# Moving work out of the gaps between the stages of a gated cross-attention and mixture-of-experts layer on one core

## Chip, cores and metric

One core of a Trainium2 chip runs the whole layer in one launch. The metric is the device time in microseconds (us) from the start to the end of that launch; lower is better. Engines are named as in the profile: PE (TensorE matmul), PEld (its weight load), DVE (VectorE), ACT (ScalarE), POOL (GpSimd), SP (SyncE); SPq, ACTq and POOLq are DMA issues on those engines' queues.

## What is computed

128 batches of 64 tokens with width 128 go through a gated cross-attention (16 heads of 8) and a gated mixture of experts (8 experts, the best 2 for each token, plus one shared expert):

```python
xn = layernorm(x)
q, k, v = xn @ Wq.T + bq, ctx @ Wk.T + bk, ctx @ Wv.T + bv
scores = where(pad == 0, -1e9, q @ k.T / sqrt(8)) + src_mask
x = x + tanh(g_xattn) * (softmax(scores) @ v @ Wo.T + bo)
h = layernorm(x)
p, i = top_k(softmax(h @ router_w + router_b), 2);  p = p / sum(p)
moe = sum_e combine[e] * (gelu((h @ w1[e] + b1[e]) * gate[e]) @ w2[e] + b2[e])
shared = (gelu((h @ sw1 + sb1) * sgate) @ sw2 + sb2) * sigmoid(shared_weight)
x = x + tanh(g_ffn) * (layernorm(moe + shared) * ln_g + ln_b)
```

## The kernel before

8192 tokens are cut into 64 tiles of 128 tokens (two batches each); four tiles are a quad, so there are 16 quads. Three stages follow each other, each a block of its own with a barrier of all engines at its end.

**Attention** (`attention`, L177 on). Every engine runs a hand-written software pipeline over tiles: `step(j)` walks eight tiles, `n` is the tile, `u` its place in the quad, `q` the quad. In one tile PE does, in this order: the output projection of tile n-3 (`project_out`, L430), the scores of tile n (`scores`, L371 and the mask matmul L376), a small piece for another quad (`feed_a`), the row sums and values of tile n-2 (`values`, L415 and L422), the transpose of the row maxima of tile n (`turn_maxima`, L385), the transposes of the probabilities of tile n-1 (`turn`, L406), another piece (`feed_b`: L462, L468, L474 or L481) and the subtraction of the maxima inside PSUM (`subtract`, L393). Between L376 and L385, DVE reduces the maxima (L549) and splits them into a high and a low part (L554, L559). ACT copies the turned maxima out of PSUM (`mT`, L911), which `subtract` needs, and then the two halves of the turned probabilities (`PT`, L916), which `values` of the next tile needs; then it takes the exponential (L872).

Behind the attention of a quad comes its routing: `norms`, `xn2` (the second layer norm on ACT, L891), logits, top 2 (`route_a`), prefix counts (`positions`), row numbers (`route_b`, whose L704 writes `slots`). POOL then writes each token's normed row into two expert lists in DRAM, with eight indirect DMAs for each quad (L171, called by `scatter`, L946). `xn2` has two buffers, so L891 of quad q waits until the scatters of quad q-2 have landed (`scattered`). A turned copy of the same rows, `xn2T`, stays on the chip for the shared expert.

**Experts** (`experts`, L967 on). At its start the first weights are fetched by ACT's queue (L1132), the second ones too (L1134, in pieces of 512 bytes for each expert and chunk), POOL fills the rows that pad each expert's list (L1282 to L1287), DVE scales the shared expert's constants (L1160 to L1163), builds the table of which expert and which rows each step of 256 rows takes (`table`, L1174 to L1204), scales the biases (L1209, L1211) and splits the first weights into two parts (L68 and L70, eight times). SP then writes the pads behind each list (L1052, eight, each at an address read from `ends`) and behind the last list (L1056, three), waits for all of them and for the scatters, and loads the first rows. In the loop each step of PE is: first layer of step t+1 (L76 to L78), transposes of the rows of step t+2 (L1088), reading the number of the expert into a register, second layer of step t (L1110). There are 68 steps.

**Combine** (`combine`, L1310 on). Eight groups of eight tiles. PE computes the shared expert for all 16 quads (`hidden`, L1362; `shared`, L1371), ACT its gelu (L1496); DVE adds expert results and shared result (`share`, L1391), normalises and adds x; the result is stored.

The order in all of it is that of the code; no scheduler stands between.

Of the kernel before, what the change touches and what calls it, by code (L numbers as in the profile page):

```python
# [26 lines left out]
P = 128  # L27
D = 128
# [5 lines left out]
E = 8  # L34
F = 512
FS = 256
QT = 4
# [3 lines left out]
SL = 256  # L41
NEG = -1.0e9
# [99 lines left out]
def shared_memory(nc, ctx, NT):  # L142
# [10 lines left out]
    m.slots = sb("slots", [P, 2, QT, 2], I32)  # L153
    m.scattered = [sem(f"scattered{i}") for i in range(2)]
# [6 lines left out]
    m.shared_in = sem("shared_in")  # L161
    m.pairs = [ctx.enter_context(nc.psum_tensor(f"pair{i}", [P, 1024], F32)) for i in range(4)]
# [12 lines left out]
def attention(nc, a, NT, lists, m):  # L175
# [6 lines left out]
    with ExitStack() as ctx:  # L182
# [120 lines left out]
        def _(sp):  # L303
# [36 lines left out]
            for i, n in enumerate(("ln_g", "ln_b")):  # L340
                sp.dma_start(m.ln_row[:, i, :], a[n].unsqueeze(0).broadcast_to([P, D])).then_inc(m.shared_in, 16)

# [8 lines left out]
        def _(pe):  # L351
# [133 lines left out]
            def step(j):  # L485
                for v in range(2 * QT):
# [31 lines left out]
        def _(ve):  # L518
# [225 lines left out]

            def norms_and_routes(*which):
# [61 lines left out]
            def step(j):  # L807
                for v in range(2 * QT):
# [25 lines left out]
                    between(7, *place)  # L834

# [5 lines left out]
        def _(ac):  # L841
# [4 lines left out]
            ac.wait_ge(setup_pool, 5)  # L846

# [16 lines left out]
            def step(j):  # L864
                for v in range(2 * QT):
# [47 lines left out]
                    if exists(n - 1, NT):  # L913
                        for h in range(2):
                            need(ac, turned, n - 1, per=2, k=h + 1)
                            ac.activation(PT[:, (u - 1) % 2, h * 512:(h + 1) * 512], pt_ps[h][:, :], ACT.Copy)\  # L916
                                .then_inc(PT_ready, 1)
# [16 lines left out]
        def _(po):  # L934
# [7 lines left out]
            po.wait_ge(setup_dve, 9)  # L942

# [6 lines left out]
            def step(j):  # L950
                for v in range(2 * QT):
# [3 lines left out]
                    if u == 2 and exists(q - 3, NQ):  # L955
                        scatter(n, q - 3, 1 - par, range(0, 3))
                    if u == 3 and exists(q - 3, NQ):
                        scatter(n, q - 3, 1 - par, range(3, 6))
                    if u == 0 and exists(q - 4, NQ):
# [6 lines left out]
def experts(nc, a, NT, REGION, lists, results, m):  # L966
# [7 lines left out]
    FC = F // P  # L974
    HB = FC * SL // 512
    T = steps_listed(NT)
    cst, gates, count, banks = m.cst, m.gates, m.count, m.banks
    sw2, scols, sb2_row, shared_in = m.sw2, m.scols, m.sb2_row, m.shared_in
    with ExitStack() as ctx:
        sb, sem = tools(nc, ctx)  # L980
        w1 = sb("w1", [P, E, 2, F])
        w2 = sb("w2", [P, E, FC, D])
        gate_c = sb("gate_c", [P, FC, E])
        b1g_c = sb("b1g_c", [P, FC, E])
        b2_row = sb("b2_row", [P, E, D])

        pad_rows = sb("pad_rows", [P, E + 1, 2, ROW])
# [18 lines left out]

        h_ps, y_ps, t_ps = [banks[0:2], banks[2:4]], banks[4:6], banks[6:8]

        biases_in, w2_in = sem("biases_in"), sem("w2_in")
        w1_in = [sem(f"w1_in{i}") for i in range(2)]  # L1010
        shared_scaled, biases_ready = sem("shared_scaled"), sem("biases_ready")
        plan_step, pads_ready, pads_in, table_ready = (sem(n) for n in ("plan_step", "pads_ready", "pads_in", "table_ready"))
# [8 lines left out]
        SHARED_IN = 16 * 7  # L1021
# [18 lines left out]

        block = ctx.enter_context(nc.Block())

        @block.sync
        def _(sp):
            sp.dma_start(gate_c[:, :, :], a["gate"]).then_inc(biases_in, 16)
            sp.dma_start(b1g_c[:, :, :], a["b1"]).then_inc(biases_in, 16)
            sp.dma_start(b2_row[:, :, 0:D], a["b2"].unsqueeze(0).broadcast_to([P, E, D])).then_inc(biases_in, 16)
            sp.wait_ge(table_ready, 1)
            sp.wait_ge(pads_ready, 2)
            for e in range(E):  # L1050
# [508 lines left out]
```

## Time and profile before

| what | value |
|---|---|
| time, median of 3 runs | 844.17 us (842.84 to 847.23) |
| the profiled execution, its own time | 840.96 us |
| its span, first to last instruction | 839.1 us |
| busy: PE, PEld | 687.0 us (82%), 536.9 us (64%) |
| busy: DVE, ACT, POOL | 621.1 us (74%), 523.4 us (62%), 280.6 us (33%) |
| mean granted clock of TensorE | 0.939 of full speed |
| the chain that ended last | DVE 7%, PE 2%, issue 2% of the span |

The whole-span shares are means over three stages with different limits. The slices of the page show the stages: PE is 90% busy or more up to about 420 us, then there is a stretch of 80 us in which its tenths read 8, 4, 1, 0, 4, and from 500 to 740 us it is at 9 again. "Idle before, releaser" in a row is the time for which an engine stood still just ahead of an instruction, and what it was waiting for.

### The profile page before, as it was taken

The numbers are of one execution on the slowest core, as the hardware profiler recorded it, in microseconds if no ns is written. First come the engines' busy times: TensorE is split into PE (matmuls) and PEld (weight loads), VectorE is DVE, ScalarE is ACT, GpSimd is POOL, SyncE is SP. The second block draws the span as 40 slices with busy tenths as digits, with TensorE's granted clock in tenths as the row PEclk, the third lists the DMA queues.
The fourth block names the chain that finished last, engine by engine and source line by source line (L and its number), as shares of the span: only waits on it lengthen the run. The fifth ranks groups of instructions, "written<-read, shape, count | busy, mean of one in ns | idle before, by whom it ended". The sixth has DMA issues, their size and how long they took to land. (4 is left out here: it accounts for less than half of the span.)

```text
span 839.1 us, 25065 instructions
## 1 busy us (share of the span) xinstructions
PE 687.0 (82%) x8074; PEld 536.9 (64%) x8075; DVE 621.1 (74%) x2328; ACT 523.4 (62%) x1115; POOL 280.6 (33%) x293
## 2 busy tenths in 40 slices
PE   1789999999999999999841049999999999969870
PEld 0366666666666666666530039899999999956650
DVE  5477888888888888888671838766666666628998
ACT  1567778777777777777521025566666666638983
POOL 2000022233322223323256305655555555530000
PEclk9999999999999999999975569999999999989995
DMA  4111102222211122310111842222222222244552
GB/s 122 38 39 39 52 28 71 59 77 77 75 49 56 59 75 77 88 34 34 37 52 60 259 71 64 72 75 76 76 76 76 75 76 75 75 114 116 160 151 90
DMA packets 75728, 64.59 MB, mean 77 GB/s; under 512 B 8320, under 2 KB 62848, under 8 KB 75648
## 3 DMA queue, kind: packets, MB, share of 16 engines
q1 hardware_dynamic: 54448, 33.50, 16.1%
q0 software_dynamic: 8448, 17.45, 6.5%
q10 hardware_dynamic: 12752, 12.58, 4.6%
q8 instruction: 49, 0.80, 0.4%
q14 instruction: 31, 0.25, 0.1%
HBM read 36.22 MB, written 23.09 MB: 71 GB/s over the span
## 5 line engine op out<-in xcount | busy, mean ns | idle before, releaser
L171 POOL DMA_INDIRECT expert_lists<-xn,slots x128 | 124.5, 973 | 331.3 <-PE pair L422 299.7
L1150 ACT ACTIVATE hT<-pair,b1g_c,gate_c 128x256 f32<-128x256 f32 x272 | 138.6, 563 | 92.8 <-PE pair L78 86.3
L1297 POOL DMA_INDIRECT expert_results<-y,dest x136 | 144.1, 1060 | 130.1 <-DVE y L1266 109.1
L1110 PE MATMUL pair<-w,hT 128*128 x1088 | 134.9, 277 | 0.2 <-issue 0.2
L1110 PEld LDWEIGHTS pair<-w,hT 128*128 128x128 f32 x1088 | 127.1, 192 | 3.1 <-issue 1.8
L549 DVE TENSOR_REDUCE mx<-pair 128x16 f32<-128x1024 f32 x64 | 77.9, 1217 | 15.9 <-PE pair L376 14.4
L76 PE MATMUL pair<-rT,w_now 128*128 128x256 f32 x276 | 84.2, 305 | 2.3 <-DVE rT L70 2.2
L1237 DVE CAST w_now<-w 128x1024 fp32r x71 | 50.8, 716 | 38.2 <-issue 37.1
L872 ACT ACTIVATE prob<-pair 128x1024 f32<-128x1024 f32 x64 | 65.9, 1029 | 20.7 <-PE pair L393 19.7
L78 PE MATMUL pair<-rT,w_now 128*128 128x256 f32 x276 | 78.5, 284 | 0.0
L77 PE MATMUL pair<-rT,w_now 128*128 128x256 f32 x276 | 78.4, 284 | 0.0
L916 ACT ACTIVATE PT<-pair 128x512 f32<-128x512 f32 x128 | 69.4, 594 | 10.3 <-PE pair L406 8.8
L371 PE MATMUL pair<-kbd,qg 64*64 64x256 f32 x1024 | 71.8, 397 | 0.0
L406 PE MATMUL pair<-cst,prob 128*128 128x128 f32 x512 | 66.4, 273 | 0.0
L1088 PE MATMUL pair<-cst,rows 128*128 128x128 f32 x140 | 27.3, 277 | 44.5 <-DMA rows<-expert_lists 44.5
L576 DVE SCALAR_TENSOR_TENSOR x_all<-pair,gates,x_all 128x128 f32<-128x128 f32 x64 | 22.4, 351 | 54.5 <-PE pair L430 53.6
L565 DVE RECIPROCAL rsum<-pair 128x128 f32<-128x128 f32 x64 | 60.7, 949 | 0.3 <-PE pair L422 0.3
L406 PEld LDWEIGHTS pair<-cst,prob 128*128 128x128 f32 x512 | 56.6, 141 | 0.1
L68 DVE CAST rT<-pair 128x256 fp32r<-128x256 f32 x70 | 29.6, 423 | 35.8 <-PE pair L1088 35.7
L76 PEld LDWEIGHTS pair<-rT,w_now 128*128 128x128 f32 x276 | 53.2, 193 | 3.7 <-issue 3.6
L77 PEld LDWEIGHTS pair<-rT,w_now 128*128 128x128 f32 x276 | 53.4, 193 | 0.0
L78 PEld LDWEIGHTS pair<-rT,w_now 128*128 128x128 f32 x276 | 53.1, 192 | 0.0
(176 smaller groups left out, 1427.1 us busy)
## 6 DMA issues: line engine op xcount, KB each, us to landing
rows<-expert_lists SPq DMA_DIRECT2D x70, 130.0 KB, 2.2
yin<-expert_results SPq DMA_DIRECT2D x16, 512.0 KB, 5.5
x_all<-in_x SPq DMA_DIRECT2D x16, 256.0 KB, 4.5
cT<-in_ctx_T SPq DMA_DIRECT2D x16, 256.0 KB, 2.9
pad_k<-in_mask_BxS_ik SPq DMA_DIRECT2D x16, 256.0 KB, 4.2
xn2T<-x2T ACTq DMA_DIRECT2D x16, 256.0 KB, 2.3
out<-res ACTq DMA_DIRECT2D x7, 512.0 KB, 4.7
expert_results<-y,dest POOLq DMA_INDIRECT x136
```

What stands on the lines that cost most here:

```text
L76: pe.matmul(out, ah, bh, start=True, stop=False)
L77: pe.matmul(out, ah, bl, start=False, stop=False)
L78: return pe.matmul(out, al, bh, start=False, stop=True)
L171: po.indirect_dma_start(lists[:, :], bass.IndirectOffsetOnAxis(ap=m.slots[:, par, t, k:k + 1], axis=0), m.xn2[:, par, t, :], None).then_in ...
L371: pe.matmul(ps[S * b:S * b + S, at:at + 256], qg[rows, par, s, u * P + S * b:u * P + S * b + S], kbd[rows, par, 2 * u + b].rearrange("p j ...
L406: t = pe.transpose(pt_ps[h][:, i * P:(i + 1) * P], prob[:, u % 2, p * P:(p + 1) * P], ident)
L549: ve.tensor_reduce(mx[:, u % 2, :], sc_ps[u % 2][:, :].rearrange("p (h k) -> p h k", k=S), X, ALU.max, negate=True).then_inc(maxed, 1)
L872: ac.activation(prob[:, (u - 1) % 2, :], sc_ps[(u - 1) % 2][:, :], ACT.Exp).then_inc(exped, 1)
L916: ac.activation(PT[:, (u - 1) % 2, h * 512:(h + 1) * 512], pt_ps[h][:, :], ACT.Copy)\
L1110: last = pe.matmul(y_ps[par][:, h * D:(h + 1) * D], hT[:, par, c, h * P:(h + 1) * P], w2[:, bass.ds(e, 1), c, :].rearrange("p a d -> p (a ...
L1150: ac.activation(hT[:, par, c, :], h_ps[par][c // 2][:, (c % 2) * SL:(c % 2 + 1) * SL], ACT.Gelu, bias=b1g_c[:, c, bass.ds(e, 1)], scale=ga ...
L1297: po.indirect_dma_start(results[:, :], bass.IndirectOffsetOnAxis(ap=dest[:, par, h, :], axis=0), y[:, par, h, :], None).then_inc(sent[par] ...
```

## The change

It has six parts.

1. In the attention pipeline PE turns the probabilities of tile n-1 before the maxima of tile n, and ACT copies the first half of the probabilities ahead of the maxima.
2. The pad rows are made by POOL at the start of the attention stage; the pads behind the last list are written by SP in that stage; the biases and the gate are loaded there, and DVE scales all constants in a new function `prepare`, called in the tail of the attention stage.
3. The last quad's eight scatters move from the attention stage to the start of the experts stage. The list ends come first on DVE there, and the eight remaining pads are issued by SP (four) and ACT (four) ahead of the table.
4. The two expert weights lie in DRAM by partition, so that the second ones are read in runs of 8 KB.
5. The shared expert of the first four quads (`EARLY = 4`) is computed at the start of the experts stage and kept in `xn2T`; the combine stage starts with quad 4.
6. In the experts loop PE reads the number of the expert ahead of the first layer.

```diff
@@ attention, PE and ACT
+                    if exists(n - 1, NT):
+                        turn(n - 1, (u - 1) % QT)
                     if exists(n, NT):
                         turn_maxima(n, u)
-                    if exists(n - 1, NT):
-                        turn(n - 1, (u - 1) % QT)
...
+                    if exists(n - 1, NT):
+                        copy_turned(n - 1, u - 1, 0)
                     if exists(n, NT):
...
                         ac.activation(mT[0:S + 2 * H, u % 2, :].bitcast(F32R), sc_ps[(u + 1) % 2][0:S + 2 * H, 0:P],
                                       ACT.Copy).then_inc(max_flat, 1)
                     if exists(n - 1, NT):
-                        for h in range(2):
...
+                        copy_turned(n - 1, u - 1, 1)
@@ attention, DVE: behind everything else of tile u = 1 of quad 16
+                    if (q, u) == (NQ, 1):
+                        prepare()
@@ attention, SP
+            sp.dma_start(m.b2_row[:, :, :], a["b2"].unsqueeze(0).broadcast_to([P, E, D])).then_inc(m.shared_in, 16)
+            sp.wait_ge(m.pads_ready, 2)
+            for i in range(3):
+                at = E * (NT * P + SL) + i * SL
+                sp.dma_start(lists[at:at + SL, :].rearrange("(t p) d -> p t d", p=P), m.pad_rows[:, E])\
+                  .then_inc(m.tail_in, 16)
@@ attention, POOL
-                    if u == 2 and exists(q - 3, NQ):
+                    if u == 2 and exists(q - 3, NQ - 1):
                         scatter(n, q - 3, 1 - par, range(0, 3))
@@ experts
+        def pads(eng, es):
+            eng.wait_ge(ends_ready, 1)
+            eng.wait_ge(pads_ready, 2)
+            for e in es:
+                at = eng.value_load(ends[0:1, e:e + 1], min_val=e * REGION, max_val=e * REGION + TOK)
+                eng.dma_start(lists[bass.ds(at, SL), :].rearrange("(t p) d -> p t d", p=P), pad_rows[:, e])\
+                  .then_inc(pads_in, 16)
...
+            pads(sp, range(E // 2))
             sp.wait_ge(table_ready, 1)
...
+            hidden(0)
+            for q in range(EARLY):
+                if q + 1 < EARLY:
+                    hidden(q + 1)
+                second(q)
...
             def body(t, par, i):
+                e = expert(pe, t)
                 first_layer(t + 1, 1 - par)
                 turn(t + 2, par, i + 1)
-                second_layer(t, par, expert(pe, t))
+                second_layer(t, par, e)
...
+            pads(ac, range(E // 2, E))
             for es in halves:
-                ac.dma_start(w2[:, es], a["w2"][es].rearrange("e (c f) d -> f e c d", f=P)).then_inc(w2_in, 16)
+                ac.dma_start(w2[:, es], a["w2"][:, es]).then_inc(w2_in, 16)
...
+            scatter_rows(po, lists, m, (NQ - 1) % 2, range(2 * QT))
             po.wait_ge(table_ready, 1)
@@ combine
-            hidden(0)
-            for q in range(NGR * 2):
+            hidden(EARLY)
+            for q in range(EARLY, NGR * 2):
```

Each line number in the row listings is that of the kernel it is from. First PE in the attention stage, one tile of the steady part, before (`mx_hl` are the split maxima, `prob` the probabilities):

```order
L376 MATMUL pair<-key_r,mask_hl 128x512 x2
L448 MATMUL pair<-cst,xn 128x128 x4
L415 MATMUL pair<-PT,head_ones 32x128 x8
L422 MATMUL pair<-PT,vb 32x64 x16
L385 MATMUL pair<-cst,mx_hl 96x128
L406 MATMUL pair<-cst,prob 128x128 x8
L468 MATMUL pair<-cst,xn 128x128 x4
L393 MATMUL pair<-head_r,mT 128x512 x2
```

and with the change:

```order
L392 MATMUL pair<-key_r,mask_hl 128x512 x2
L464 MATMUL pair<-cst,xn 128x128 x4
L431 MATMUL pair<-PT,head_ones 32x128 x8
L438 MATMUL pair<-PT,vb 32x64 x16
L422 MATMUL pair<-cst,prob 128x128 x8
L401 MATMUL pair<-cst,mx_hl 96x128
L484 MATMUL pair<-cst,xn 128x128 x4
L409 MATMUL pair<-head_r,mT 128x512 x2
```

The eight transposes of the probabilities have moved ahead of the one of the maxima; nothing else of the tile has. Then ACT at the end of the attention stage and the start of the experts stage, before:

```order
L875 ACTIVATE r_m<-r_m 128x4
L182 UNCONDITIONAL_BRANCH
L1127 UNCONDITIONAL_BRANCH
L1132 DMA w<-in_w 128x4x512 x2
L1134 DMA w<-in_w 128x16x128 x2
L1030 TENSOR_LOAD pairs
```

and with the change, from the last of its four pads on (`hs_early` is the gelu of the early quads):

```order
L1088 TENSOR_LOAD ends
L1088 ISA x2
L1089 ISA
L1089 DMA expert_lists<-pad_rows 128x2x130
L1202 DMA w<-in_w 128x2048 x2
L1208 ACT_TABLE_LOAD
L1208 ACTIVATE hs_early<-pair,scols 128x512 x4
L1213 ACTIVATE xn2T<-pair 128x512
L1208 ACTIVATE hs_early<-pair,scols 128x512 x2
L1213 ACTIVATE xn2T<-pair 128x512
```

Between the first weights and the second ones ACT now reads four list ends and issues four pads, and behind the second weights stand eight gelus and four copies of the early quads, all ahead of its part of the expert loop.

## Rows read from the trace of the kernel before

**Rows 1.** Engines by stretch: length, busy time (count) of each engine, PEclk, DMA share, GB/s.

```profile
460.00:490.00 30.00, 0.00 (x0) 0.00 (x0) 19.19 (x46) 0.56 (x2) 8.08 (x22) 0.50 0.87 214
```

**Rows 2.** Waits of PE, 0 to 470 us: us in total, times, longest.

```profile
PE pair L385 <- DVE mx_hl L559: 27.3, 37, 1.8
```

**Rows 3.** Timeline, one attention tile: start, duration, instructions, idle before and releaser.

```profile
252.17 0.63 PE L422 MATMUL pair<-PT,vb 128*32 128x64 f32 x32
...
253.54 0.31 PE L385 MATMUL pair<-cst,mx_hl 128*96 128x128 f32 x1 [0.74 <-DVE mx_hl L559]
...
253.69 1.04 PE L406 MATMUL pair<-cst,prob 128*128 128x128 f32 x8
...
253.88 0.27 ACT L911 ACTIVATE mT<-pair 96x128 fp32r<-96x128 f32 x1 [0.78 <-PE pair L385]
...
255.51 0.48 PE L393 MATMUL pair<-head_r,mT 32*128 32x512 f32 x2
```

**Rows 4.** Groups of ACT, 60 to 400 us: busy, mean ns, idle before.

```profile
L916 ACT ACTIVATE PT<-pair 128x512 f32<-128x512 f32 x110 | 59.7, 594 | 7.5 <-PE pair L406 6.1
...
L891 ACT ACTIVATE xn<-x_all,ln_s,ln_r 128x128 f32<-128x128 f32 x52 | 21.4, 483 | 7.3 <-DMA expert_lists<-xn,slots 6.9
```

**Rows 5.** Timeline, POOL at the attention stage's end: two of the last nine scatters.

```profile
451.18 0.96 POOL L171 DMA_INDIRECT expert_lists<-xn,slots  x1 [0.30 <-issue]
...
461.29 0.96 POOL L171 DMA_INDIRECT expert_lists<-xn,slots  x1 [0.30 <-issue]
```

**Rows 6.** Timeline of the start of the experts stage.

```profile
464.51 2.05 POOL L1282 MEMSET pad_rows<- 128x2340 f32 x1 [2.26 <-POOLq L182]
464.51 1.01 ACTq L1132 DMA_DIRECT2D w<-in_w  x2
...
464.63 2.08 DVE L1161 TENSOR_SCALAR sw<-sw,gates 128x256 f32<-128x256 f32 x1
...
467.23 7.22 ACTq L1134 DMA_DIRECT2D w<-in_w  x1
...
475.31 8.56 SPq L1052 DMA_DIRECT2D expert_lists<-pad_rows  x8
...
485.32 0.69 DVE L1237 CAST w_now<-w 128x1024 fp32r x1 [1.24 <-issue]
...
494.40 0.69 PE L1088 MATMUL pair<-cst,rows 128*128 128x128 f32 x2 [43.92 <-DMA rows<-expert_lists]
...
496.06 0.58 PE L76 MATMUL pair<-rT,w_now 128*128 128x256 f32 x1
...
497.83 1.28 ACT L1150 ACT_TABLE_LOAD   x1 [30.64 <-PE pair L78]
...
500.49 2.29 PE L1110 MATMUL pair<-w,hT 128*128 x16
```

**Rows 7.** Timeline, start of the combine stage.

```profile
747.68 5.34 PE L1362 MATMUL pair<-xn2T,sw 128*128 128x512 f32 x8 [6.76 <-PEq L979]
...
749.76 0.78 ACT L1496 ACTIVATE hs<-pair,scols 128x512 f32<-128x512 f32 x1 [12.79 <-PE pair L1362]
...
754.13 2.45 ACT L1474 ACTIVATE second<-yin,weight 128x128 f32<-128x128 f32 x8 [0.30 <-DMA yin<-expert_results]
...
754.92 1.12 DVE L1391 SCALAR_TENSOR_TENSOR acc<-yin,weight,pair 128x128 f32<-128x128 f32 x4 [12.76 <-PE pair L1371]
```

**Rows 8.** Chain that ended last, one quad of the shared expert on PE: start, us, what.

```profile
756.52 1.78 PE pair L1371 x16
758.31 1.72 PE pair L1362 x4
```

**Rows 9.** Waits of DVE, 747 to 840 us: us in total, times, longest.

```profile
DVE acc L1391 <- PE pair L1371: 15.3, 3, 12.8
```

**Rows 10.** The expert loop: one weight copy of DVE, and the page's row of L1110's weight loads.

```profile
726.75 0.77 DVE L1237 CAST w_now<-w 128x1024 fp32r x1 [0.53 <-issue]
...
L1110 PEld LDWEIGHTS pair<-w,hT 128*128 128x128 f32 x1088 | 127.1, 192 | 3.1 <-issue 1.8
```

More of the change, by code:

```diff
@@ L41 @@
 SL = 256
+EARLY = 4
 NEG = -1.0e9
@@ L942, in _ @@
             po.wait_ge(setup_dve, 9)
+            po.memset(m.pad_rows[:, :, :, :], 0.0).then_inc(m.pads_ready, 1)
+            po.wait_ge(m.pads_ready, 1)
+            po.memset(m.pad_rows[:, :, :, D:D + 1], -1.0)
+            for e in range(E + 1):
+                for h in range(2):
+                    last = po.tensor_scalar(m.pad_rows[:, e, h, D + 1:ROW], cst[:, C_PART:C_PART + 1],
+                                            float(2 * NT * P + e * SL + h * P), None, ALU.add)
+            last.then_inc(m.pads_ready, 1)
             def scatter(n, q, par, which):
@@ L1080, in _, with hidden, second @@
             ident = cst[:, C_ID:C_ID + P]
+            def hidden(q):
+                for c in range(SC):
+                    if q >= 2:
+                        pe.wait_ge(sh_gelued, (q - 2) * SC + c + 1)
+                    pe.matmul(sh_ps[q % 2][c][:, :], sw1[:, c * P:(c + 1) * P], xn2T[:, q * QW:(q + 1) * QW],
+                              start=True, stop=True).then_inc(sh_done, 1)
+            def second(q):
+                pe.wait_ge(sh_gelued, q * SC + SC)
+                if q >= 2:
+                    pe.wait_ge(kept, q - 1)
+                for t in range(QT):
+                    for c in range(SC):
+                        last = pe.matmul(sy_ps[q % 2][:, t * D:(t + 1) * D], hs[:, q % 2, c, t * P:(t + 1) * P],
+                                         sw2[:, c, :], start=(c == 0), stop=(c == SC - 1))
+                last.then_inc(sy_done, 1)
+            hidden(0)
[3 more added lines that the diff above has]
+                second(q)
             def turn(t, par, i):
@@ L1131, in _, with shared_gelu, keep @@
             for k, es in enumerate(halves):
[L1132 removed]
+                ac.dma_start(w1[:, es, 1, :], a["w1"][:, es]).then_inc(w1_in[k], 16)
+            pads(ac, range(E // 2, E))
             for es in halves:
[L1134 to L1135 removed]
+                ac.dma_start(w2[:, es], a["w2"][:, es]).then_inc(w2_in, 16)
+            def shared_gelu(q):
+                if q >= 2:
+                    ac.wait_ge(sy_done, q - 1)
+                for c in range(SC):
+                    ac.wait_ge(sh_done, q * SC + c + 1)
+                    ac.activation(hs[:, q % 2, c, :], sh_ps[q % 2][c][:, :], ACT.Gelu, bias=scols[:, 2, c:c + 1],
+                                  scale=scols[:, 0, c:c + 1]).then_inc(sh_gelued, 1)
+            def keep(q):
+                ac.wait_ge(sy_done, q + 1)
+                ac.activation(xn2T[:, q * QW:(q + 1) * QW], sy_ps[q % 2][:, :], ACT.Copy).then_inc(kept, 1)
+            shared_gelu(0)
+            for q in range(EARLY):
+                if q + 1 < EARLY:
+                    shared_gelu(q + 1)
+                keep(q)
             ac.wait_ge(table_ready, 1)
@@ L1280, in _ @@
         def _(po):
-            po.memset(pad_rows[:, :, :, :], 0.0).then_inc(pads_ready, 1)
-            po.wait_ge(pads_ready, 1)
-            po.memset(pad_rows[:, :, :, D:D + 1], -1.0)
-            for e in range(E + 1):
-                for h in range(2):
-                    last = po.tensor_scalar(pad_rows[:, e, h, D + 1:ROW], cst[:, C_PART:C_PART + 1],
-                                            float(2 * TOK + e * SL + h * P), None, ALU.add)
-            last.then_inc(pads_ready, 1)
+            scatter_rows(po, lists, m, (NQ - 1) % 2, range(2 * QT))
             po.wait_ge(table_ready, 1)
```

121 lines of the change are left out of this document (62 added, 59 removed).

## Prediction

> **What bounds the kernel now.** I read the engines stretch by stretch first, then what PE waits for, then the timelines of single places. The three stages have different limits. In the attention stage PE is the bound: nearly all it waits for there is one thing, the turning of the maxima, 27.3 us in 37 waits [rows 2]. In one such tile PE ends the values at 252.80, stands still for 0.74 us until DVE has split the maxima, and only then turns the probabilities of the tile before, which have long been ready [rows 3]. Between the stages nothing is the bound for long: from 460 to 490 us PE has no instruction at all, its granted clock is at 0.50 (the 1.2 GHz level) and the DMA engines are 87% busy [rows 1]. The order of events there: POOL issues the last scatters until 462.25 [rows 5], the next stage begins at 464.51, the pads go out only from 475.31 behind the table, and the first rows reach PE at 494.40 [rows 6]. In the expert loop PE is full. In the combine stage DVE is the bound once PE's shared expert has got ahead: it waits for PE three times, 15.3 us, of which 12.8 are the start of the stage [rows 9].
>
> **Maxima behind the probabilities.** The eight transposes take 1.04 us [rows 3], more than the usual wait of 0.7, so the waits close. The first tile has nothing to turn (1.8 us stay), so 25 us of 27.3 can go. What comes in their place: the subtraction L393 needs the flattened maxima, and ACT now copies them behind half of the probabilities (594 ns [rows 4]). With both, the copy is ready 0.34 + 0.27 = 0.61 us after the turning starts [rows 3]; in the tiles u = 0, 1 and 3 the piece between covers that (at u = 0 L393 starts 1.97 us after L385; without the 1.04 of the transposes 0.9 are left). For u = 2, where the piece is short, I estimate 0.12 us, 16 times: 2 us. The larger charge is u = 1. ACT's second norm L891 waits for the landing of scatters, 6.9 us over 13 quads [rows 4]. Today ACT has about as much slack in that tile as PE idles, and PE does not feel it; with PE's idle time gone it goes through to L393, and the tile comes 0.7 us sooner towards a landing that does not move with it. I charge all of it and a little more: 6.9 x 16 / 13 = 8.5, with 0.1 us in each quad, 10 us. Net 25 - 2 - 10 = 13, rounded up to **-14 us** as some of these waits are still covered. Ends: nothing covered twice, -22; everything given back but a few us, -3.
>
> **Pads made in the prologue.** 20 instructions of POOL move ahead of the attention pipeline, where DVE is busy. Their price is in the rows: DVE's L1161, 256 elements, took 2.08 us and ended with POOL's memset of 2.05 [rows 6], so POOL holds it up. In the prologue DVE's chain of norms leads to the first scores, so one such stall goes to the end in full: **+2 us** (0 to +4, if the small ones behind the memset collide too). In the experts stage they cost nothing before and save nothing of their own.
>
> **Tail of the attention stage.** `prepare` puts six DVE instructions behind the routing of quad 13. I put them at 3 us, an estimate: without POOL's memset beside it L1161 loses nearly all of its 2.08 us [rows 6], and the longest of the rest works on 1024 elements. POOL is what paces the tail: spacing 1.26 us, 24 scatters for the last three quads. Quad 14's row numbers may come a good 1 us later, since its first scatter has to follow quad 13's last anyway. Cost 0, up to +3 if POOL was in fact just in time. The loads that SP gains (512 KB of biases, three pads) lie behind its last quad load, far from any wait: 0.
>
> **The last eight scatters.** They occupy POOL from 452.44 (one spacing behind 451.18) to 462.25 [rows 5], and the stage cannot end before. DVE's last routing step ends before them. So the stage ends **10.1 us** earlier (8 x 1.26). They run beside the table instead; their landing then gates SP's first row load, at about +12.5 to +15 us from the new stage's start S.
>
> **From S to the first layer.** Before: S = 464.51, PE's first transposes at S + 29.9, first layer at S + 31.6, second layer at S + 36.0 [rows 6]. After, in parallel:
> - DVE: the constants are gone. From the end of L1161, 466.71, to that of the first copy of weights L1237, 486.01, are 19.3 us [rows 6]: the table, the splitting, and the biases, which go too. Ready at S + 18 to 19.
> - Rows: pads of SP go out from S + 0.3, 1.07 us each (8.56 for 8), ACT's four behind the first weights, S + 1.5 to 5.8. Pads, first weights and scatters together should be on their way until about S + 15; rows in place at S + 17 to 19.
> - PE and ACT, early quads: ACT issues 1.01 (first weights), four pads at 1.07 and two second weights at about 0.5, so it is free at S + 6.4; the Gelu table takes 1.28 [rows 6], two gelus 0.78 each [rows 7]; second(0) starts at S + 9.5. A quad is 1.78 + 1.72 us on a warm PE [rows 8], twice that while the clock is low. PE has by then been idle for some 4 us, so I take the first 3.5 us cold: six pieces, about 12 us. PE is free at **S + 21.5**, last of the three.
> So the transposes come at S + 21.5 instead of S + 29.9: **-8.4 us**. The first layer then runs warm behind them, and the table load (1.28, between L76 and the first gelu) is done: the 6.1 us from 494.40 to 500.49 become about 5, **-1.1**. With the 10.1 that is -19.6. Ends: PE still warm at S + 9.5, -22; rows late behind 5.8 MB of traffic (4.2 of weights, 1.1 of pads, 0.5 of scatters), -12.
>
> **Second weights in runs of 8 KB.** The issue of the second half held ACT for 7.22 us, against 0.5 for one of the first weights [rows 6]; I take it that the many pieces fill the queue, and that 0.5 holds for the new shape. Were ACT still held, the early quads and with them everything up to the loop would be 6.7 us later, the sum 6.7 smaller. The Trainium skill (DMA: Bandwidth & Descriptors, Specifications) says that transfers of 512 bytes and more already run at line rate; by that the longer runs bring nothing and ACT stays held, the sum with it 6.7 smaller.
>
> **Combine.** PE has four quads less in front, so DVE's waits behind the first go: 15.3 - 12.8 = 2.5 [rows 9]. The first one shortens to the landing of the data, which ACT shows at 754.1, against 754.92 [rows 7]: 0.8. ACT's gelus of quads 4 and 5 still stand ahead of its first weighing, as those of 0 and 1 did, which takes back little. **-3 us** (-1 to -3.5). `share` reads from another memory: 0.
>
> **Expert number ahead of the first layer.** Today nothing shows before L1110: 3.1 us idle in 1088 weight loads [rows 10]. I take 0 for the move; below is what speaks against it.
>
> **Sum**, against the profiled execution: 840.96 + 2 - 14 - 19.6 - 3 = **806.4 us**. That execution lay 3.2 us below the median of the runs shown and 1.9 below the fastest; I name **808 us**, between the two readings. A measurement of this kernel tells about 0.5% (4 us) from no change.
>
> **Rivals.**
> 1. *The maxima only move the wait.* ACT is in order too: L393 then waits for the copy of the maxima behind half of the probabilities and behind late scatters, and the attention stage gives 0 to 3 us. For it: 6.9 us of waits on landings. Against it: the pieces between cover three tiles of four. 840.96 + 2 - 2 - 19.6 - 3 = 818; with the median 820.
> 2. *The hand-over is still slow.* ACT stays held (6.7), or pads and scatters of 520-byte rows land late beside the weights: 813 to 817. For it: the DMA engines are at 87% there [rows 1].
> 3. *The register read is exposed.* PE's read of the expert's number now stands between the second layer and the first, where its sequencer has least work queued. DVE shows what such a read costs when nothing covers it, 0.53 us before each L1237 [rows 10]; with the array to refill (0.3, half of the cold L76's 0.58 [rows 6]) 0.8 us in each of 68 steps is +55, and the time is 861, slower. It decides from 0.51 us a step. Against it: the old place was covered by queued matmuls, and the new one has 16 of them ahead.
> 4. *Everything goes through*: attention -20, PE warm at the hand-over: 797.
>
> **Chances.** Forecast (799 to 814) 0.50; rival 1, 0.22; rival 2, 0.14; rival 4, 0.09; rival 3, 0.04, and 0.01 for a mixture that ends near no change. Four of these lie below 840, so faster by over 0.5%: 0.94; within it 0.02; slower 0.04. The range leaves out rival 3 and the outer edges of 1, 2 and 4: 796 to 824.
>
> **What would show it.** Right: no wait of PE on the split maxima behind the prologue and the period of a quad down by about 1 us; the first transposes of the experts stage at S + 20 to 23, right behind the last early matmul; ACT's issues of the second weights under 1 us; DVE's only wait in the combine stage the first. Wrong: PE idle before the subtraction, with ACT's copy as releaser; PE idle between early matmuls and transposes, with DMA as releaser; gaps of some tenths before each first layer.

## The result and the profile after

The changed kernel takes 809.4 us (median; 807.23 to 810.95, 8 runs) where the kernel before takes 843.51 us (841.56 to 847.23, 8 runs): a ratio of 0.9593 (0.9573 to 0.9613), 34.1 us less. The forecast was 808 us in a range of 796 to 824. The profiled executions stand closer together than the medians, 811.24 against 840.96 us, spans 809.4 and 839.1, so the terms below add up to 29.7 us, not to 34.

Waits of PE in the changed kernel, 0 to 470 us: us in total, times, longest (L401 is the turning of the maxima, L409 the subtraction, L484 the transposes of the second norms, L1136 the early quads' second layer, L1152 the first transposes of expert rows):

```profile
PE pair L484 <- ACT xn L926: 12.6, 3, 6.6
PE pair L464 <- DVE kT L731: 11.5, 13, 9.1
...
PE pair L409 <- ACT mT L948: 4.8, 11, 0.6
PE pair L1127 <- PEq L190: 4.5, 1, 4.5
PE pair L1136 <- ACT hs_early L1208: 4.2, 1, 4.2
PE pair L401 <- DVE mx_hl L575: 2.2, 2, 1.8
...
PE pair L1152 <- DMA rows<-expert_lists: 1.9, 1, 1.9
```

The 27.3 us on the split maxima [rows 2] are down to 2.2. In their place stand 4.8 on the copy of the maxima, and the waits on ACT's second norms have grown to 12.6. They were not new; in the kernel before, the same view has

```profile
PE pair L468 <- ACT xn L891: 7.7, 2, 6.1
```

What ACT's second norms themselves wait for is in the groups of ACT, 60 to 400 us (busy, mean ns, idle before and releaser):

```profile
L907 ACT ACTIVATE prob<-pair 128x1024 f32<-128x1024 f32 x57 | 58.4, 1025 | 15.3 <-PE pair L409 15.0
...
L926 ACT ACTIVATE xn<-x_all,ln_s,ln_r 128x128 f32<-128x128 f32 x56 | 23.1, 483 | 21.3 <-DMA expert_lists<-xn,slots 21.3
```

The same line waited 7.3 us before [rows 4], now 21.3. In the steady quads ACT is ready for it 1.49 us after POOL issues the last scatter of the quad before it, where it was 2.28, and the landing comes 2.36 us behind that issue at the soonest. So it now waits in every quad.

One of these waits is far longer than the rest. Part 2 moved SP's loads of the biases (`b_row`) and the last pads to about 342 us, and there the changed kernel has:

```profile
341.76 0.43 SPq L352 DMA_DIRECT2D b_row<-in_b  x1
...
341.76 0.96 POOL L179 DMA_INDIRECT expert_lists<-xn,slots  x1 [0.30 <-issue]
...
342.23 2.56 SPq L356 DMA_DIRECT2D expert_lists<-pad_rows  x3
...
349.51 1.65 ACT L926 ACTIVATE xn<-x_all,ln_s,ln_r 128x128 f32<-128x128 f32 x4 [6.26 <-DMA expert_lists<-xn,slots]
...
351.74 1.09 PE L484 MATMUL pair<-cst,xn 128*128 128x128 f32 x4 [4.27 <-ACT xn L926]
```

This scatter landed 7.75 us behind its issue, and PE stood still for 4.27 us.

Timeline of the changed kernel from the end of the attention stage to the first second layer (the experts stage begins at S = 445.58; L1127 and L1136 are the early quads):

```profile
441.83 0.96 POOL L179 DMA_INDIRECT expert_lists<-xn,slots  x1 [0.30 <-issue]
...
445.58 1.00 ACTq L1199 DMA_DIRECT2D w<-in_w  x2
...
445.62 5.62 PE L1127 MATMUL pair<-xn2T,sw 128*128 128x512 f32 x8 [4.50 <-PEq L190]
...
446.77 3.84 SPq L1089 DMA_DIRECT2D expert_lists<-pad_rows  x4
...
447.61 3.73 ACTq L1089 DMA_DIRECT2D expert_lists<-pad_rows  x4
...
451.68 0.94 ACTq L1202 DMA_DIRECT2D w<-in_w  x2
...
452.64 1.28 ACT L1208 ACT_TABLE_LOAD   x1 [11.86 <-issue]
...
455.44 2.96 PE L1136 MATMUL pair<-sw,hs_early 128*128 128x128 f32 x16 [4.20 <-ACT hs_early L1208]
...
456.20 0.96 POOL L179 DMA_INDIRECT expert_lists<-xn,slots  x1 [0.31 <-issue]
...
462.36 0.69 DVE L1308 CAST w_now<-w 128x1024 fp32r x1 [1.06 <-issue]
...
464.21 3.73 PE L1136 MATMUL pair<-sw,hs_early 128*128 128x128 f32 x32
...
467.68 13.06 SPq L1109 DMA_DIRECT2D rows<-expert_lists  x5
...
469.88 0.59 PE L1152 MATMUL pair<-cst,rows 128*128 128x128 f32 x2 [1.93 <-DMA rows<-expert_lists]
...
471.50 0.56 PE L77 MATMUL pair<-rT,w_now 128*128 128x256 f32 x1
...
477.03 1.95 PE L1174 MATMUL pair<-w,hT 128*128 x16
```

The last scatter of the attention stage is issued until 442.79, where it was 462.25; ACT's four pads take 3.73 us and its second weights 0.94, where the second half alone took 7.22 [rows 6]; PE has no more long hole. But the first row load goes out only at S + 22.1, and PE, done with the early quads at 467.94, stands 1.93 us for it. Then its clock is low: 0.57 in the mean of the stretch below, 0.50 (the 1.2 GHz level) in each microsecond of it from 471 to 476. Engines by stretch of the changed kernel (length; busy of PE, PEld, DVE, ACT, POOL; PEclk; DMA share; GB/s):

```profile
460.00:469.60 9.60, 7.95 (x55) 6.32 (x53) 1.96 (x4) 4.90 (x7) 0.00 (x0) 1.00 0.88 264
469.60:477.60 8.00, 7.03 (x36) 6.64 (x37) 3.50 (x9) 3.94 (x10) 0.00 (x0) 0.57 0.23 52
477.60:490.00 12.40, 12.06 (x103) 11.66 (x101) 10.55 (x29) 6.93 (x17) 5.68 (x5) 1.00 0.20 50
```

What SP waited for ahead of that row load (waits of SP's queue, 440 to 475 us):

```profile
SPq L1101 <- DMA expert_lists<-xn,slots: 16.2, 1, 16.2
```

In the expert loop (first fence, the page's row of the second layer's weight loads) the 3.1 us of idle time [rows 10] are gone, and in the combine stage (second fence, waits of DVE, 720 to 810 us) only the first wait of weight is left, now for data:

```profile
L1174 PEld LDWEIGHTS pair<-w,hT 128*128 128x128 f32 x1088 | 126.8, 192 | 0.0
```

```profile
DVE acc L1456 <- DMA yin<-expert_results: 12.7, 1, 12.7
DVE acc L1464 <- ACT second L1539: 0.3, 1, 0.3
```

Measured on the two profiled executions, term by term: prologue (first maxima reduction at 32.31, before 30.89) +1.4; attention from there to the row numbers of quad 13 387.9 against 399.3, -11.4; from there to the start of the experts stage 25.4 against 34.3, -8.9 (10.1 for the scatters, 1.2 given back); S to the first second layer 31.45 against 35.98, -4.5; the loop from there to the combine stage 243.9 against 247.1, -3.3; combine 88.5 against 91.5, -3.0. The sum is -29.7.

### The profile page after: what moved, and what is told of

Its sections match the earlier page's. It is cut to its first block and busy times, and to the rows that moved or that the text cites. A ratio compares the mean times of both kernels' runs of the same rounds, so it can differ in the third digit from the quotient of the medians.

```text
span 809.4 us, 25062 instructions
## 1 busy us (share of the span) xinstructions
PE 693.4 (86%) x8074; PEld 541.4 (67%) x8075; DVE 620.7 (77%) x2328; ACT 522.7 (65%) x1117; POOL 279.9 (35%) x293
## 5 line engine op out<-in xcount | busy, mean ns | idle before, releaser
L179 POOL DMA_INDIRECT expert_lists<-xn,slots x128 | 127.4, 995 | 314.9 <-PE pair L438 280.2
L1360 POOL DMA_INDIRECT expert_results<-y,dest x136 | 141.4, 1039 | 119.8 <-DVE y L1337 98.8
L1174 PE MATMUL pair<-w,hT 128*128 x1088 | 132.6, 275 | 0.0
L881 ACT ACTIVATE PT<-pair 128x512 f32<-128x512 f32 x128 | 75.4, 590 | 28.0 <-PE pair L422 27.7
L422 PE MATMUL pair<-cst,prob 128*128 128x128 f32 x512 | 69.9, 279 | 0.0
L422 PEld LDWEIGHTS pair<-cst,prob 128*128 128x128 f32 x512 | 54.9, 141 | 5.8
L77 PEld LDWEIGHTS pair<-rT,w_now 128*128 128x128 f32 x276 | 53.7, 195 | 3.9 <-issue 3.8
L69 DVE CAST rT<-pair 128x256 fp32r<-128x256 f32 x70 | 29.7, 424 | 31.8 <-PE pair L1152 31.7
L78 PEld LDWEIGHTS pair<-rT,w_now 128*128 128x128 f32 x276 | 54.0, 196 | 0.0
L79 PEld LDWEIGHTS pair<-rT,w_now 128*128 128x128 f32 x276 | 53.8, 195 | 0.0
L592 DVE SCALAR_TENSOR_TENSOR x_all<-pair,gates,x_all 128x128 f32<-128x128 f32 x64 | 22.4, 351 | 39.2 <-PE pair L446 39.2
L392 PE MATMUL pair<-key_r,mask_hl 128*128 128x512 f32 x128 | 48.3, 459 | 0.0
```

The costliest lines, as they stand in the source:

```text
L77: pe.matmul(out, ah, bh, start=True, stop=False)
L78: pe.matmul(out, ah, bl, start=False, stop=False)
L79: return pe.matmul(out, al, bh, start=False, stop=True)
L179: po.indirect_dma_start(lists[:, :], bass.IndirectOffsetOnAxis(ap=m.slots[:, par, t, k:k + 1], axis=0), m.xn2[:, par, t, :], None).then_in ...
L422: t = pe.transpose(pt_ps[h][:, i * P:(i + 1) * P], prob[:, u % 2, p * P:(p + 1) * P], ident)
L881: ac.activation(PT[:, u % 2, h * 512:(h + 1) * 512], pt_ps[h][:, :], ACT.Copy).then_inc(PT_ready, 1)
```

## The experiments

e1, e2, e6, e7 and e8 with e12 take the parts apart, the others follow what the profiles showed. "L2" is the first second layer of the experts, S the start of their stage. Each ratio is to the kernel before, measured in the same rounds; that kernel took 843.51 us in the rounds of the result and 841.73 to 842.60 in those below. A difference to the changed kernel is one of medians from different rounds and is sure to about 2 us only: by the ratios e3 is 9.7 us below it instead of 11.5, e9 11.7 instead of 13, and e12 5.5 above it instead of 4.3.

**e1: part 1 alone on the kernel before.**

```diff
-    if exists(n, NT): turn_maxima(n, u)
     if exists(n - 1, NT): turn(n - 1, (u - 1) % QT)
+    if exists(n, NT): turn_maxima(n, u)
...
+    if exists(n - 1, NT): copy_turned(n - 1, u - 1, 0)
```

> The kernel before with part 1 of the change alone (PE turns the probabilities ahead of the maxima, ACT copies the first half ahead of the maxima). Theory, from the two profiles: between the first maxima reduction (30.89 us before, 32.31 after) and the row numbers of quad 13 (430.20 before, 420.17 after) the attention stage lost 11.4 us, and nothing else of the change acts there. So this kernel is 10 to 13 us below the kernel before, ratio 0.985 to 0.988, and its waits of ACT's second norm on landed scatters rise from 10.4 us to 20 or more. Rival (the maxima only move the wait): 0 to 3 us, ratio 0.996 to 1.000, with PE idle before the subtraction instead.

825.45 us, ratio 0.9804 (0.978 to 0.9829): 16.4 us less. In its trace the attention stretch is 384.7 us, 14.7 shorter. PE's waits:

```profile
PE pair L468 <- ACT xn L895: 9.7, 4, 6.7
...
PE pair L393 <- ACT mT L917: 4.3, 10, 0.6
...
PE pair L385 <- DVE mx_hl L559: 2.2, 2, 1.8
```

The gain is real and somewhat over the theory's; the give-back by landed scatters is there without any other part. What the theory had wrong is that nothing else of the change acts in this stretch. Near 342 us, in the quad in which the changed kernel waited 6.26 us, this kernel waits

```profile
342.36 1.65 ACT L895 ACTIVATE xn<-x_all,ln_s,ln_r 128x128 f32<-128x128 f32 x4 [3.64 <-DMA expert_lists<-xn,slots]
```

and the quad takes 25.9 us, against 28.5 in the changed kernel and 27.8 to 29.1 in the seven others that have part 2 and the old order of the scatters, which wait 5.5 to 6.9 us there. So the loads that part 2 adds cost some 2.6 us in this stage, an estimate from these two quads. No run takes them out alone.

**e2: the register read back in its old place.**

```diff
-    e = expert(pe, t)
     first_layer(t + 1, 1 - par)
     turn(t + 2, par, i + 1)
-    second_layer(t, par, e)
+    second_layer(t, par, expert(pe, t))
```

> The changed kernel with part 6 undone: PE reads the expert's number between the transposes and the second layer again. In the profiles the stretch from the first second-layer matmul of the experts stage to the start of the combine stage shrank from 247.2 to 243.9 us, which I had not forecast. Theory: the read had cost PE about 0.05 us in each of 68 steps where it stood, so the stretch is 247 us again and the kernel 3 us slower than the changed one. Rival: the stretch shrank because of when rows and weights arrive at its start, or by chance; then it stays at 244 us and the time does not change.

812.76 us, 0.9651 (0.9627 to 0.9675). The loop takes 246.4 us against 243.9, and the page's row shows the idle time again:

```profile
L1174 PEld LDWEIGHTS pair<-w,hT 128*128 128x128 f32 x1088 | 126.9, 192 | 2.8 <-issue 0.9
```

The read costs 2.5 us over the loop in its old place, none that shows in the new one.

**e3: the scatters of a quad as four and four.** Instead of three, three and, in the next quad's first tile, two, so that the last of them land a tile earlier.

```diff
-    if u == 2 ...: scatter(n, q - 3, 1 - par, range(0, 3))
-    if u == 3 ...: scatter(n, q - 3, 1 - par, range(3, 6))
-    if u == 0 ...: scatter(n, q - 4, par, range(6, 8))
+    if u == 2 ...: scatter(n, q - 3, 1 - par, range(0, 4))
+    if u == 3 ...: scatter(n, q - 3, 1 - par, range(4, 8))
```

> The changed kernel with POOL's eight scatters of a quad issued four in tile u = 2 and four in u = 3, none in u = 0 of the next quad. In the changed kernel ACT's second norm (u = 1) waits 24.1 us in 13 waits for scatters to land. Theory: these waits are what eats half of the gain from the maxima; with the last two scatters a tile earlier they go, but for those in the tail, where POOL is the bound (about 8 us of them stay), and the attention stage is 6 to 10 us shorter. Rival: ACT has slack in that tile, the waits cost next to nothing and the time stays within 2 us; then PE, DVE's maxima or the late copy of the maxima hold the stage.

797.93 us, 0.9478 (0.9454 to 0.9502), 11.5 below the changed kernel (9.7 by the ratios). Groups of ACT, 60 to 400 us:

```profile
L926 ACT ACTIVATE xn<-x_all,ln_s,ln_r 128x128 f32<-128x128 f32 x56 | 23.0, 483 | 3.4 <-DMA expert_lists<-xn,slots 3.4
```

ACT's wait falls from 21.3 to 3.4 us and the attention stretch from 387.9 to 377.4. The landings were what held the new order. Nearly half of the gain, 4.8 us, is the one quad beside part 2's loads, which now takes 23.7 us instead of 28.5. PE's waits on the copy of the maxima fell too, from 4.8 us to 2.4.

**e4: the second weights behind the first row loads, on SP.**

```diff
-    for es in halves: ac.dma_start(w2[:, es], a["w2"][:, es])
...
     load(1, 1, False)
+    for es in halves: sp.dma_start(w2[:, es], a["w2"][:, es])
```

> The changed kernel with the second expert weights fetched by SP behind the first two row loads instead of by ACT at the start of the experts stage. In the changed kernel the last scatter, issued 10.6 us after the stage's start S, lands at about S + 22, while the second weights land at S + 21 to 23; the first row load goes out at S + 22.1, and PE, free at S + 22.4, waits 1.9 us for the rows and then runs at half clock for 7 us. Theory: the scatters share the DMA engines with the second weights; without those the row load goes out by S + 17, the transposes follow the last early matmul without a gap at S + 22.5, PE stays at the full clock, and the kernel gains 3 to 5 us. Rival 1: the pads are what lands late (8.6 to 13.4 us after their issue), the row load moves by under 2 us, no gain. Rival 2: the second weights now land after PE wants them (about S + 26), which takes the gain back.

811.54 us, 0.9638 (0.9614 to 0.9663): no gain. PE's timeline shows why:

```profile
466.12 0.60 PE L1154 MATMUL pair<-cst,rows 128*128 128x128 f32 x4
...
468.91 0.28 PE L79 MATMUL pair<-rT,w_now 128*128 128x256 f32 x1
471.93 0.42 PE L77 MATMUL pair<-rT,w_now 128*128 128x256 f32 x1 [2.74 <-issue]
```

The row load goes out at S + 17.8 instead of 22.1, again released by the landing of the scatters, and the transposes follow the early quads without a gap. So the second weights' traffic had delayed that landing. PE then stands 2.74 us ahead of the loop, where the code waits for those weights, its clock falls, and L2 comes at S + 31.55 as before.

**e5: the pads behind DVE's set-up.**

```diff
-    po.wait_ge(setup_dve, 9)
+    po.wait_ge(setup_dve, 15)
```

> The changed kernel, but POOL starts the memset of the pad rows only when DVE has issued its last set-up copy (it waits for 15 set-up steps of DVE instead of 9). In the changed kernel DVE's three set-up instructions L556 to L558 took 1.76 to 1.85 us each beside POOL's memset of 2.05 us, and the first maxima reduction came at 32.31 us instead of 30.89. Theory: POOL's memset holds up only instructions like these; beside the statistics that come next it does no harm, the first maxima reduction is back at 31 us and the kernel gains 1.3 to 1.7 us (ratio to the kernel before lower by 0.0015 to 0.002, near the limit of what five rounds tell; the profile decides). Rival: the memset holds up whatever DVE does next by the same 1.8 us; then nothing changes.

808.69 us, 0.9602 (0.9572 to 0.9631), not to be told from the changed kernel. The first maxima reduction comes at 30.98 instead of 32.31, and DVE's three set-up instructions show the cause. Changed kernel, then e5:

```profile
9.34 2.05 POOL L977 MEMSET pad_rows<- 128x2340 f32 x1 [2.89 <-DVE st L549]
...
9.59 1.85 DVE L556 CAST key_r<-cst 128x64 fp32r<-128x64 f32 x1
```

```profile
9.65 0.17 DVE L556 CAST key_r<-cst 128x64 fp32r<-128x64 f32 x1
```

The place of the 1.3 us is shown, their worth in the time lies below what the runs resolve.

**e6: the last eight scatters back in the attention stage.**

```diff
-    if u == 2 and exists(q - 3, NQ - 1): ...
+    if u == 2 and exists(q - 3, NQ): ...
...
-    scatter_rows(po, lists, m, (NQ - 1) % 2, range(2 * QT))
```

> The changed kernel with part 3 undone for the scatters: quad 15's eight scatters are in the attention stage again. My prediction charged them 10.1 us at the end of that stage. Theory: the stage ends 10 us later, but the rows' way to PE in the next stage gets shorter, since in the changed kernel it was these scatters that landed last (the first row load went out at S + 22.1): transposes at S + 22.4 behind the last early matmul instead of S + 24.3, and PE at the full clock behind them. Net 5 to 8 us slower than the changed kernel, ratio to the kernel before 0.966 to 0.969. Rival: the full 10 us.

821.05 us, 0.9737 (0.9711 to 0.9763), 11.7 above the changed kernel. S is 12.1 us later (some 3 of them in the attention stretch of this execution). The row load then goes out at S + 18.2, released by the pads, which land last here; but PE has the early quads until S + 25.0, so the transposes come no sooner than in the changed kernel (S + 24.8 against 24.3). ACT's issues took longer here:

```profile
459.73 4.90 ACTq L1089 DMA_DIRECT2D expert_lists<-pad_rows  x4
...
464.97 1.24 ACTq L1202 DMA_DIRECT2D w<-in_w  x2
```

**e7: the second weights in pieces of 512 bytes again.**

```diff
-    ac.dma_start(w2[:, es], a["w2"][:, es])
+    ac.dma_start(w2[:, es], a["w2"][es].rearrange("e (c f) d -> f e c d", f=P))
```

> The changed kernel with the second expert weights in their old layout, 512 bytes a piece. Theory: ACT is held some 7 us by the issue of the second half, as in the kernel before (7.22 us), so the early gelus start at S + 15 instead of S + 8.3, PE finishes the early quads at S + 28 to 29 and the kernel is 4 to 6 us slower than the changed one (rows hide 1.9 of it). Rival, by the Trainium skill (DMA: Bandwidth & Descriptors, Specifications), by which pieces of 512 bytes run at line rate: layout changes nothing, ACT's issues take under 1.5 us each and the time stays within 2 us.

818.33 us, 0.9702 (0.9674 to 0.973), 8.9 above the changed kernel. Timeline of ACT:

```profile
454.96 8.28 ACTq L1202 DMA_DIRECT2D w<-in_w  x1
463.28 1.28 ACT L1208 ACT_TABLE_LOAD   x1 [8.34 <-issue]
464.57 2.78 ACT L1208 ACTIVATE hs_early<-pair,scols 128x512 f32<-128x512 f32 x4
```

The issue holds ACT for 8.28 us, the early quads end at S + 32.6 instead of 22.4, and the first layer follows them. The first row load, which waits for scatters and pads and not for these weights, went out at S + 21.1, against 22.1. The weights themselves moved more slowly. Engines by stretch while they are under way, in e7 and, in long runs, in e4 (last number GB/s; the DMA engines are full in both):

```profile
464.00:470.00 6.00, 3.93 (x17) 3.92 (x18) 0.40 (x1) 3.45 (x6) 0.00 (x0) 0.50 1.03 307
```

```profile
465.40:469.40 4.00, 2.98 (x24) 2.57 (x23) 2.44 (x7) 1.36 (x3) 0.00 (x0) 1.00 1.00 424
```

That costs nothing here: the transfers end at about S + 24, and PE comes to the second layer only at S + 37.5.

**e8 and e12: no early quads.** e8 sets `EARLY = 0` and leaves ACT's order in the combine stage as the change has it; e12 also gives ACT the order of before (the added loop below is in e12 alone).

```diff
-EARLY = 4
+EARLY = 0
...
+    for g in range(2):
+        gelu(g * 2)
+        gelu(g * 2 + 1)
+        weigh(g)
```

> The changed kernel with EARLY = 0: no quad of the shared expert in the experts stage, all 16 in the combine stage. Theory: the combine stage is 3 us longer (91.4 instead of 88.5 us from its first load of results); at the start of the experts stage nothing is gained, since there the rows come last (row load at S + 22.1 with and without), and the Gelu table's load (1.28 us) stands in front of the first gelu again: 3 to 4 us slower than the changed kernel. Rival: the early quads are in the way at the hand-over (PE free only at S + 22.4, and their traffic on ACT's queue); without them the second layer starts 2 us or more sooner and the two kernels are within 1.5 us.

860.3 us, 1.0216 (1.0186 to 1.0245), far from both expectations. Waits of PE in its combine stage:

```profile
PE pair L1430 <- ACT hs L1557: 48.7, 7, 8.5
```

With the order of the change ACT's gelus stand only one group ahead of DVE, which the four early quads make enough; without them PE waits for ACT in each group. This kernel changed two things and says nothing of the worth of the early quads. e12 separates them:

> The changed kernel with EARLY = 0 again, but with ACT's order in the combine stage as in the kernel before, where the gelus run two groups ahead of the normalising. The first try with EARLY = 0 kept the order of the changed kernel, in which they run one group ahead when no early quads exist: PE waited 48.7 us for gelus and the combine stage took 138 us. Theory, as for that try: the combine stage takes 91.4 us instead of 88.5 to 89.5, the start of the experts stage does not get shorter (second layer at S + 30.3 in the first try, against 28.5 to 31.4 in the kernels with early quads), and the kernel is 2 to 4 us slower than the changed one, ratio 0.963. Rival: the early quads bring nothing in the sum, ratio 0.959 to 0.960.

813.71 us, 0.9658 (0.9633 to 0.9683): 4.3 us above the changed kernel. The combine stage takes 92.0 us, as before (91.5), against 88.5 in the changed kernel and 88.7 to 89.9 in the others with early quads; L2 comes at S + 30.5, behind transposes at S + 23.5 and 7.0 us of cold first layer. The early quads are worth 2 to 3.5 us in the combine stage, and at the start of the experts stage they cost nothing that shows.

**e9, e10: the parts that helped, together.** e9 is the changed kernel with the edits of e3 and e5; e10 adds that of e4, with the wait for the second weights moved to the first second layer.

```diff
-    pe.wait_ge(w2_in, 32)
...
     def second_layer(t, par, e):
+        if isinstance(t, int) and t == 0:
+            pe.wait_ge(w2_in, 32)
```

> The changed kernel with two edits together: eight scatters of a quad issued four and four (that alone was at 797.9 us, ratio 0.948 to the kernel before) and POOL's pad memset started behind DVE's set-up (that alone brought the first maxima reduction from 32.3 to 31.0 us). Theory: they act at different places and add up, ratio 0.946 to 0.947, 796 to 797 us. Rival: the four scatters are back to a wait elsewhere, and the 1.3 us are lost in it; ratio 0.948.

> The kernel with both edits, and the second expert weights fetched by SP behind the first two row loads, with PE's wait for them moved from ahead of the loop to ahead of the first second layer. With the late fetch alone the rows came to PE without a gap (transposes at S + 22.75) but PE then stood still for 2.7 us at the wait ahead of its second first layer. Theory: with that wait moved behind the second first layer, PE loses at most 1 us to it, starts its second layer at S + 28 to 28.5, and the kernel is 0 to 1.5 us below the one with two edits. Rival: the weights land at S + 28 or later whatever stands before them, the second layer starts at S + 29 and nothing is gained over the fetch at the start.

e9: 796.38 us, 0.9454 (0.9434 to 0.9474), the fastest kernel of the case, 13 us below the changed one. e10: 797.08 us, 0.9454 (0.9433 to 0.9475); its L2 stands at S + 27.6 instead of 28.7, and that 1.1 us does not show in the time. In e9 PE also stood still between the early quads and the transposes, for 1.21 us, and kept its clock (e9, stretch from 456 us):

```profile
456.00:464.00 8.00, 6.98 (x57) 6.51 (x57) 5.38 (x16) 4.40 (x11) 0.00 (x0) 1.00 0.20 50
```

From the first transposes to L2 it took 5.1 us, where the changed kernel took 7.15.

**e11: four and four in the kernel before.** The edit of e3 on before.

> The kernel before with the scatters issued four and four, and nothing else. Theory of my prediction: in the kernel before ACT's waits on landed scatters (10.4 us) lie inside the time for which PE stands still at the maxima, so they cost nothing and this kernel is within 2 us of the kernel before (ratio 0.998 to 1.000); the same edit took some 10 us off the changed kernel because PE has no such idle time left there. Rival: landed scatters always were on the path, and this kernel gains 5 us or more.

843.53 us, 1.0017 (1.0 to 1.0033): nothing gained. ACT's wait for the landings fell from 10.4 to 1.2 us, and PE's wait for the split maxima went from 27.3 to:

```profile
PE pair L385 <- DVE mx_hl L559: 29.8, 37, 1.8
```

What the landings cost lay inside the idle time on the maxima. The same edit is worth 0 there and 10 to 11.5 us in the changed kernel, where part 1 has taken that idle time away and part 2 has put its loads beside one quad's scatters. Behind part 1 alone it was not run.

## Why the prediction came out as it did

The total was right; not every term was. That it came out within 1.4 us of the median is in part luck: errors of opposite sign met in it, and the two profiled executions lie off their medians in the direction that helps.

- **Maxima.** The mechanism and its give-back were right: waits on the maxima to 2.2, a subtraction that waits for ACT (put at 2; 4.8 in all, 2.4 once e3 has taken the late scatters away), scatters that come through (put at 10; e3 gave 10.5 of attention time back). Forecast -14, -11.4 in this profiled execution and -8.5 to -13.2 in the others with the same order in the attention stage; e1, without part 2, has -14.7 there and 16.4 us in the medians. Rival 1 (0 to 3 us) is out. e11 and e3 together bear out the step of it that was argued: the slack that covered the landings was PE's idle time.
- **Loads of SP moved into the attention stage.** Forecast 0, as they lie "far from any wait". This step failed: beside them a scatter landed 7.75 us behind its issue, and ACT's second norm waited 6.26 us for it and PE 4.27 us for the norm. Against e1, which lacks these loads, the quad is 2.6 us longer, and that is most of the 3.3 us by which the attention stretch fell short of e1's. So the 10 us charged for landings were right in size, but some 2.6 of them came from a cause that the prediction had put at nothing. That the loads are the cause is argued from e1 and not shown by a run of its own.
- **Prologue.** Forecast +2, +1.4: POOL's memset beside three instructions of DVE, e5.
- **Last scatters.** Forecast -10.1, and they are (e6: 11.7, with 3 us of attention in it). Not foreseen: 1.2 us given back. Half of it are two of quad 13's scatters beside `prepare`, which took 1.02 and 1.52 us instead of 0.96; the other half is a longer step from POOL's last scatter to S, 2.79 us against 2.26, which the other kernels with the moved scatters do not have (1.94 to 2.06).
- **S to L2.** This term was mis-sized: forecast -9.5, measured -4.5. Three steps of it failed. The early quads ended at S + 22.4, not 21.5, and in other kernels as late as S + 24.5 (e5) and 25.0 (e6), behind the rows. The rows, put in place at S + 17 to 19, came at S + 24.3: the last scatter is issued at S + 11.6 and landed about S + 22, beside the second weights' 2 MB. Either without that traffic (e4, 17.8) or without those scatters (e6, 18.2) the row load goes out 4 us earlier; adding up the bytes left out that these scatters are issued last, and the pads alone landed only at S + 18 (e6). And "runs warm" failed in this execution: the granted clock was at 0.50 for 7 us behind the gap, 7.15 us to L2 instead of 5, where e9, e5 and e7 took 5.1. So 2 of the 5 us missing belong to that execution.
- **ACT's hold.** As forecast: 0.94 us for both halves, and e7 shows 8.9 us where it is undone, against 6.7 forecast. The Trainium skill (DMA: Bandwidth & Descriptors, Specifications) puts transfers from 512 bytes on at line rate. The traces do not agree: with the DMA engines full, pieces of 512 bytes moved at 307 GB/s (e7) and runs of 8 KB at 424 (e4). The conclusion that the longer runs bring nothing was wrong as well, and for the time by another way: what they save is the time for which the issue holds ScalarE, 8.28 us.
- **Expert number.** Forecast 0, measured -3.3, and -2.5 by e2. The 3.1 us of idle weight loads [rows 10] were this read; I saw them and called them nothing. Rival 3 had the sign wrong: the new place is the covered one. What covers it there was not tried apart.
- **Combine.** Forecast -3, measured -3.0; e12 confirms it to about a microsecond (92.0 us without the early quads, 88.5 to 89.9 with them).

Against the profiled execution the forecast was 806.4 us and the time 811.2: 5.0 us too little from the hand-over, 2.6 from the attention stage and 1.2 from its tail, made up in part by 3.3 of the loop and 0.6 of the prologue. Of these 4.8 us the medians show 1.4: this profiled execution lies 1.8 us above its median, and 1.6 us had been added to the forecast because that of before lay low (in the end 2.6 below its median).

## What to carry to other kernels

Idle time of the bounding engine hides other waits: before it is removed, list what else is late inside it (here the landed scatters), and move that as well, since an edit worth nothing before (e11) was worth 10 to 11.5 us in the changed kernel (e3). A DMA issue is also time of the engine that issues it, so count the hold (8.28 us for the second megabyte in 512-byte pieces, 0.5 in long runs) wherever that engine has work behind it. When work moves into a gap that is already full of transfers, it is the landing that counts: the last scatter, issued some 4 us behind 2 MB of weights, landed about 10 us later. The same holds for loads moved into a busy stage to get them out of the way: ask which small transfer there has someone waiting for its landing.

## What was new of the hardware

- A read of one register by PE cost 2.5 us over 68 steps ahead of the second layer, and none that shows ahead of the first.
- The last scatter landed about 10 us behind its issue beside the second weights' reads; without them the row load went out 4.3 us earlier (e4). Beside the moved loads of SP in the attention stage a scatter took 7.75 us to land, where 2.36 us was the least.
- Beside full DMA engines the second weights moved at 307 GB/s in pieces of 512 bytes (e7) and at 424 in runs of 8 KB (e4), and the issue of their second half held ACT for 8.28 us against about 0.5.
- After a gap of 1.93 us of PE its granted clock stood at 0.50 for about 7 us, and it fell to 0.50 behind a gap of 2.74 us in e4 too; after one of 1.21 us in e9 it stayed at 1.00. Why the one and not the other stays open.
- POOL's memset of 2.05 us held three small instructions of DVE until its end (1.85 us where e5 shows 0.17). In e5 it ran beside DVE's row statistics, and these took 0.87 us for four, as without it.
